# Latent attention loop: transposes two units behind the scores, with three buffers of probabilities

### Which function is being tuned?

```python
q_hk = (hidden_q @ Wq.T).reshape(b, s, H, K)
q_big = jnp.einsum('bshk,hkq->bshq', q_hk, w_kc_q)
kv_rope = kv_c * cos[None] + _rotate_half(kv_c) * sin[None]
q_r = jnp.einsum('bshq,hqr->bhsr', q_big, W_qr)
k_r = jnp.einsum('bld,hdr->bhlr', kv_rope, W_kr)
scores = jnp.einsum('bhsr,bhlr->bhsl', q_r, k_r)
attn = jax.nn.softmax(scores, axis=-1)
ctx_c = jnp.einsum('bhsl,bld->bhsd', attn, kv_rope)
ctx_lat = jnp.einsum('bhsd,hkd->bshk', ctx_c, w_kc_kv)
out = ctx_lat.reshape(b, s, H * K) @ Wo.T
```

### What does the change do?

The transposes of a unit are put two units behind its scores, the probabilities get a third buffer, and the order on TensorE becomes scores, transposes, slice of contexts. The contexts of a group start one unit later, and the transposes of the last units and one more slice go behind the loop. To make room, `cT` is placed in memory that an earlier stage held. VectorE's and ScalarE's order inside a unit stays, with their copies two units behind.

```diff
--- before.py
+++ after.py
@@ -1460,6 +1460,9 @@
         self.wfold = hold.place("mla_wfold", [P, PAIRS, KD, 2 * L])
         self.rot = hold.place("mla_rot", [P, LEN])
         self.kv = hold.place("mla_kv", [P, self.LT, L])
+        spot = hold.next
+        self.cT = hold.place("mla_cT", [P, PAIRS, SEQ])
+        hold.next = spot
         self.wide = hold.place("fold_wide", [P, 2, WIDE_W])
         half = (LEN + 1) // 2
         self.cuts = [slice(0, half), slice(half, LEN)]
@@ -1626,6 +1629,7 @@
 
     UNITS, PER = HEADS * C, 4
     HALF = UNITS // 2
+    BEHIND = 2
 
     def __init__(self, nc, m, ctx, LEN, held):
         self.nc, self.m, self.LEN = nc, m, LEN
@@ -1649,9 +1653,9 @@
             return ctx.enter_context(nc.sbuf_tensor(f"mla_{name}", shape, F32))
         self.nh, self.nm = sb("nh", [P, 2, 2]), sb("nm", [P, 2])
         self.ss, self.tot, self.rec = sb("ss", [P, 2, 3]), sb("tot", [P, 2]), sb("rec", [P, 2])
-        self.prob, self.q2 = sb("prob", [P, 2, LEN]), sb("q2", [P, HEADS, SEQ])
+        self.prob, self.q2 = sb("prob", [P, self.BEHIND + 1, LEN]), sb("q2", [P, HEADS, SEQ])
         self.PT = sb("PT", [P, 2, LT, self.PER * P])
-        self.cT = sb("cT", [P, PAIRS, SEQ])
+        self.cT = held.cT
 
     def place(self, u):
 
@@ -1702,11 +1706,11 @@
                                       self.rot[part, at:at + width], start=True, stop=True).then_inc(self.s_sc, 1)
 
     def transposes(self, pe, v):
-        nc, m, prob = self.nc, self.m, self.prob
+        nc, m, prob = self.nc, self.m, self.prob[:, v % (self.BEHIND + 1), :]
         pe.wait_ge(self.s_pn, v + 1)
         if v:
             pe.wait_ge(self.s_pa, 2 * v)
-        nc.tensor.transpose(m.bank[0:self.LAST, 4, 0:P], prob[:, v % 2, P * (self.LT - 1):self.LEN],
+        nc.tensor.transpose(m.bank[0:self.LAST, 4, 0:P], prob[:, P * (self.LT - 1):self.LEN],
                             m.ident[:, 0, :]).then_inc(self.s_tr, 1)
         for n, tiles in enumerate(self.FULL):
             if n == 0 and v:
@@ -1715,7 +1719,7 @@
                 pe.wait_ge(self.s_pd, 2 * v + 1)
             for a, lt in enumerate(tiles):
                 last = nc.tensor.transpose(m.bank[:, 4 + (n + 1) % 3, P * a:P * a + P],
-                                           prob[:, v % 2, P * lt:P * lt + P], m.ident[:, 0, :])
+                                           prob[:, P * lt:P * lt + P], m.ident[:, 0, :])
             last.then_inc(self.s_tr, 1)
 
     def context(self, pe, p, tiles):
@@ -1754,23 +1758,21 @@
             self.scores(pe, u)
             if u + 1 < len(self.JOBS):
                 self.queries(pe, u + 1)
-            turn = u - self.PER - 1
-            if u == 5 * self.PER + 1:
+            if u >= self.BEHIND:
+                self.transposes(pe, u - self.BEHIND)
+            turn = u - self.PER - self.BEHIND
+            if turn == 4 * self.PER:
                 self.outputs(pe, 0, range(PAIRS), 7)
-            elif u == 5 * self.PER + 2:
-                self.transposes(pe, u - 1)
+            elif turn == 4 * self.PER + 1:
                 self.context(pe, 4, self.SLICES[0])
                 self.context(pe, 4, self.SLICES[1])
-                continue
             elif turn >= 0:
                 self.context(pe, turn // self.PER, self.SLICES[turn % self.PER])
-            if u:
-                self.transposes(pe, u - 1)
 
     def gpsimd_unit(self, pool, u):
         pool.wait_ge(self.s_rc, u + 1)
-        self.nc.gpsimd.tensor_scalar(self.prob[:, u % 2, :], self.prob[:, u % 2, :], self.rec[:, u % 2:u % 2 + 1], 1.0,
-                                     ALU.mult, ALU.mult).then_inc(self.s_pn, 1)
+        prob = self.prob[:, u % (self.BEHIND + 1), :]
+        self.nc.gpsimd.tensor_scalar(prob, prob, self.rec[:, u % 2:u % 2 + 1], 1.0, ALU.mult, ALU.mult).then_inc(self.s_pn, 1)
 
     def copy(self, act, v, n):
         act.wait_ge(self.s_tr, 4 * v + n + 2)
@@ -1786,31 +1788,33 @@
                                   ACT.Copy).then_inc(self.s_ctc, 1)
 
     def scalar_units(self, act, second_norm):
-        nc, m, prob, ss, CUT, MID, WIDE = self.nc, self.m, self.prob, self.ss, self.CUT, self.MID, self.WIDE
-        for u in range(self.UNITS + 1):
+        nc, m, ss, CUT, MID, WIDE = self.nc, self.m, self.ss, self.CUT, self.MID, self.WIDE
+        for u in range(self.UNITS + self.BEHIND):
+            prob = self.prob[:, u % (self.BEHIND + 1), :]
             if u == 1:
                 second_norm(act)
             if u < self.UNITS:
                 act.wait_ge(self.s_nm, u + 1)
-                if u >= 2:
-                    act.wait_ge(self.s_tr, 4 * u - 4)
+                if u > self.BEHIND:
+                    act.wait_ge(self.s_tr, 4 * (u - self.BEHIND))
                 bias = self.nm[:, u % 2:u % 2 + 1]
-                nc.scalar.activation(prob[:, u % 2, 0:CUT].rearrange("p (b n) -> p b n", b=2), m.bank[:, 0:2, 0:self.Q4],
+                nc.scalar.activation(prob[:, 0:CUT].rearrange("p (b n) -> p b n", b=2), m.bank[:, 0:2, 0:self.Q4],
                                      ACT.Exp, bias=bias, accum_out=ss[:, u % 2, 0:1]).then_inc(self.s_ex, 1)
-                nc.scalar.activation(prob[:, u % 2, CUT:MID], m.bank[:, 2, 0:WIDE],
+                nc.scalar.activation(prob[:, CUT:MID], m.bank[:, 2, 0:WIDE],
                                      ACT.Exp, bias=bias, accum_out=ss[:, u % 2, 1:2]).then_inc(self.s_ex, 1)
-                nc.scalar.activation(prob[:, u % 2, MID:self.LEN], m.bank[:, 3, 1:WIDE],
+                nc.scalar.activation(prob[:, MID:self.LEN], m.bank[:, 3, 1:WIDE],
                                      ACT.Exp, bias=bias, accum_out=ss[:, u % 2, 2:3]).then_inc(self.s_ex, 1)
                 if u + 1 < len(self.JOBS):
                     self.scalar_queries(act, u + 1)
-            if u:
-                v = u - 1
+            if u >= self.BEHIND:
+                v = u - self.BEHIND
                 if v >= 2 * self.PER:
                     act.wait_ge(self.s_pv, v // self.PER - 1)
                 self.copy(act, v, 1)
                 self.copy(act, v, 2)
-            if u > self.PER and u % self.PER == 0:
-                self.context_out(act, u // self.PER - 2)
+            turn = u - self.PER - self.BEHIND
+            if turn >= 0 and turn % self.PER == self.PER - 1:
+                self.context_out(act, turn // self.PER)
 
     def vector_unit(self, dve, u, second_norm=None):
         nc, m, PT = self.nc, self.m, self.PT
@@ -2408,7 +2412,7 @@
 
 
     LN2, LN3, LN4, OWN5, OWN6 = [("ln2", t) for t in range(C)], [("ln3", t) for t in range(C)], [("ln4", t) for t in range(C)], ("ln5", OWN), ("ln6", OWN)
-    HALF = 5 * LatentLoop.PER + 1
+    HALF = 5 * LatentLoop.PER + LatentLoop.BEHIND
     UNITS = LatentLoop.UNITS
     with nc.Block() as block:
         @block.sync
@@ -2432,6 +2436,8 @@
                 norms.tensor(pe, LN2[1], 6)
                 norms.wait(pe, LN2[1])
             loop.tensor_units(pe, second_norm)
+            loop.transposes(pe, UNITS - 2)
+            loop.context(pe, 6, loop.SLICES[2])
             loop.context(pe, 6, loop.SLICES[3])
             pe.wait_ge(loop.s_ex, 3 * UNITS)
             loop.outputs(pe, 1, range(4), 0)
@@ -2532,7 +2538,7 @@
             heads.wait(dve, 0)
             norms.vector_stats(dve, LN2[1])
             loop.vector_unit(dve, 0, lambda dve: norms.vector_apply(dve, LN2[1]))
-            for u in range(1, UNITS + 1):
+            for u in range(1, UNITS + loop.BEHIND):
                 loop.vector_unit(dve, u)
                 if u == HALF:
                     loop.add(dve, 0, 7)
```

### What did one profiled run look like?

One profiled execution on the slowest core, in us unless ns is written; L12 is line 12 of the kernel. 1 busy time (PEld: TensorE's weight loads), 2 busy tenths in 40 slices (PEclk: granted clock), 3 DMA queues, 4 the chain that ended last, 5 costly groups with the idle time before them and its releaser, 6 DMA issues. The chain is left out here.

```text
span 717.6 us, 16648 instructions; the slowest of 8 cores (711.7 to 717.6 us)
## 1 busy us (share of the span) xinstructions
PE 649.7 (91%) x6836; PEld 502.7 (70%) x6836; DVE 435.7 (61%) x939; ACT 343.2 (48%) x783; POOL 187.7 (26%) x189
## 2 busy tenths in 40 slices
PE   2988998999899988989995999999999998789998
PEld 2766886888788886878883665656566796556765
DVE  1698888787978887825545776666675136442111
ACT  2856661575338652432423667666566215442221
POOL 1042007310551016423152232332333002231211
PEclk9999999999999999978997899999999998979999
DMA  5124000600042201935007500000000199002600
GB/s 173 58 80 157 4 3 23 216 3 4 1 160 79 68 27 23 288 107 152 3 1 221 175 1 1 1 1 1 1 1 1 48 322 352 10 1 76 254 1 8
DMA packets 13099, 55.71 MB, mean 78 GB/s; under 512 B 2592, under 2 KB 6304, under 8 KB 8928
## 3 DMA queue, kind: packets, MB, share of 16 engines
q1 hardware_dynamic: 12880, 54.39, 23.3%
q10 hardware_dynamic: 144, 0.26, 0.1%
HBM read 54.46 MB, written 0.13 MB: 76 GB/s over the span
## 5 line engine op out<-in xcount | busy, mean ns | idle before, releaser
L1257 DVE SCALAR_TENSOR_TENSOR dn_ct<-dn_raw,dn_cw,dn_ct 128x256 f32<-128x256 f32 x192 | 87.9, 524 | 0.7 <-ACT dn_ct L1064 0.5
L1772 POOL TENSOR_SCALAR mla_prob<-mla_prob,mla_rec 128x1601 f32<-128x1601 f32 x32 | 51.4, 1605 | 115.0 <-DVE mla_rec L1848 115.0
L1822 DVE TENSOR_REDUCE mla_nh<-bank 128x1 f32<-128x800 f32 x64 | 60.6, 987 | 13.0 <-PE bank L1701 12.8
L780 PE MATMUL bank<-xnT,dn_w 128*128 128x256 f32 x256 | 63.5, 400 | 2.6 <-DVE dn_AT L1301 1.0
L1701 PE MATMUL bank<-mla_rot,mla_q 64*128 64x400 f32 (+1 forms) x256 | 57.0, 558 | 3.5 <-ACT xnT L216 2.5
L1798 ACT ACTIVATE mla_prob<-bank,mla_nm 128x800 f32<-128x800 f32 x32 | 29.7, 929 | 59.9 <-DVE mla_nm L1825 59.9
L780 PEld LDWEIGHTS bank<-xnT,dn_w 128*128 128x128 f32 x256 | 49.3, 199 | 10.8 <-issue 2.6
L1735 PE MATMUL bank<-mla_PT,mla_kv 128*64 128x256 f32 (+1 forms) x416 | 51.1, 386 | 2.0 <-ACT mla_cT L1784 2.0
L1717 PE MATMUL bank<-ident,mla_prob 128*128 128x128 f32 x384 | 48.4, 274 | 2.9 <-DVE mla_PT L1837 2.8
L1735 PEld LDWEIGHTS bank<-mla_PT,mla_kv 128*64 128x64 f32 (+1 forms) x416 | 28.4, 136 | 27.3 <-issue 11.6
L1717 PEld LDWEIGHTS bank<-ident,mla_prob 128*128 128x128 f32 x384 | 44.4, 145 | 4.2 <-DVE mla_PT L1837 4.1
(11 more groups left out here) (278 smaller groups left out, 1393.7 us busy)
## 6 DMA issues: line engine op xcount, KB each, us to landing
moe_ring<-in_m_w SPq DMA_DIRECT2D x16, 1152.0 KB, 16.2
dn_w<-in_dn_w SPq DMA_DIRECT2D x3, 2048.0 KB, 9.4
dn_wz<-in_dn_wz SPq DMA_DIRECT2D x4, 1024.0 KB, 9.1
dn_wo<-in_dn_wo SPq DMA_DIRECT2D x4, 1024.0 KB, 10.0
fold_square<-in_mla_square SPq DMA_DIRECT2D x4, 768.0 KB, 6.4
fold_wide<-in_mla_wide SPq DMA_DIRECT2D x4, 640.0 KB, 5.1
dn_w<-in_dn_w SPq DMA_DIRECT2D x2, 1024.0 KB, 10.6
fold_low<-in_mla_low SPq DMA_DIRECT2D x1, 1536.0 KB, 8.4
```

Of the source, the lines that this page charges most:

```text
L780: last = nc.tensor.matmul(m.bank[:, bank, SEQ * a:SEQ * a + SEQ], w[:, k, 2 * hf + a, HW * ch:HW * ch + HW], m.xnT[:, k, :], start=(k == 0 ...
L1257: t.scalar_tensor_tensor(out=ct[s][:, ch, j], in0=raw[:, ch, j, i:i + SEQ], scalar=cw[s][:, j, ch, i:i + 1], in1=ct[s][:, ch, j], op0=ALU. ...
L1772: self.nc.gpsimd.tensor_scalar(self.prob[:, u % 2, :], self.prob[:, u % 2, :], self.rec[:, u % 2:u % 2 + 1], 1.0, ALU.mult, ALU.mult).then ...
L1822: nc.vector.tensor_reduce(self.nh[:, u % 2, half:half + 1], m.bank[:, 2 * half:2 * half + 2, 0:width], mybir.AxisListType.XY, ALU.max, neg ...
```

### How long did it take before?

| what | value |
|---|---|
| median of 3 runs | 722.22 us |
| the profiled execution's own time | 719.4 us |
| its span (slowest core) | 717.6 us |
| spans of the cores | 711.7 to 717.6 us |
| TensorE busy | 649.7 us, 91% |
| VectorE busy | 435.7 us, 61% |
| ScalarE busy | 343.2 us, 48% |
| GpSimd busy | 187.7 us, 26% |
| TensorE busy from 470 to 490 us | 19.61 of 20.00 us, granted clock 1.00 |
| scores of the latent loop, first and last start | 385.5 and 549.6 us |

### What did the forecast say?

TensorE bounds the latent loop, working 19.61 of every 20 us. Added waits of 19 us, less about 2 for outputs and 3 for the start, plus 3 for the tail: net +17, less a little, 738 us; range 730 to 744.

### What happened to the run time?

New time over old: 1.030, so slower.

| | before | after |
|---|---|---|
| median of 5 runs each | 724.27 us | 744.86 us |
| ratio after to before | | 1.030, 95% interval 1.0273 to 1.0327 |
| profiled execution's own time | 719.4 us | 743.21 us |
| its span (slowest core) | 717.6 us | 741.4 us |
| TensorE busy | 649.7 us, 91% | 654.2 us, 88% |

The change made the kernel 3.0% slower, about 21.7 us. The medians contain a few disturbed runs; the ratio leaves them out. The last line of the table is read on each core as the distance between the first start of the scores' matmuls and the last start of the addition to `x`. It grew by 20.9 us, while the busy time of every engine over the whole kernel moved by less than 5 us. The cores agree on it within 1 us before and within 1.8 us after, while the spans of the cores differ by 5.9 and 6.5 us.

The account below looks back on a forecast made before the run.

Parts of the forecast that it names:

- the third set of four transposes: TensorE's transposes in each unit: due 2.66 us after the scores begin, held by VectorE's last-tile copy until 3.53, a 0.87 us loss.
- The unit with a slice of four tiles: Latent loop, unit whose slice of contexts has four tiles: ends at 5.94 us instead of 5.62.
- The sum: Latent loop: four units lose 3 x 0.87 + 0.32 = 2.9 us; the 26 units from the seventh on, 19 us.
- the unit with the outputs: Latent loop, unit containing the outputs: gives back about 2 us of old waits.
- the start: First units, where queries stand between: win about 3 us as scores no longer queue behind transposes.
- the tail: End of the loop: pays 3 us for one unit of transposes and contexts moved there.
- for records that may hide slack: Last deduction from the net +17 us: a little less, giving 738 us.
- the copies of a group get a unit more before the contexts read them: Contexts on TensorE: copies get one more unit of time, which helps remove TensorE's short waits.

### Why was the prediction right in direction and too small?

**The main cause, shown.** The changed kernel is slower because, with the transposes right behind the scores, the third set of four transposes waits in every unit for VectorE's copy of the last tile, which shares bank 4 with it and stands behind two reductions and a minimum. The wait is 0.69 us in a steady unit and 20.4 us in the profile after, against 2.8 us before. Three runs show it. With the last tile moved behind the slice and into bank 5, which takes the wait away and keeps the order, the loop from its first scores to its last residual addition fell from 203.5 to 187.5 us. With the slice put back ahead of the transposes it fell to 187.0. With the wait made longer by 0.59 us it rose to 221.3, and the kernel to 761.87 us. TensorE's granted clock is 1.00 in the steady units before and after. Of the 20.9 us that the loop lost, about 16.5 are this wait and 4.4 are the distance of two units. The memory of the change is no part of it: the kernel before with only the three buffers and the moved `cT` has the same 182.6 us for the loop as without them.

**The unit, right.** The prediction put the transposes' third set at 2.66 us behind the start of the scores, the end of VectorE's copy at 3.5, and the unit at 5.46 us in place of 4.59. The trace after has units of 5.46 us, with the copy ending at 3.38 and the set starting at 3.43 us. The unit with a slice of four tiles was put at 5.94 us; the trace has 5.89.

The time of a whole group was less exact. The sum took 4.59 us before for each of the three units with a slice of three, but they took 4.56, 4.75 and 4.59, so four units grew by 2.76 us (19.52 to 22.28) and not by 2.93. The seventh unit hid this: it now holds the first slice of four, which stood in the sixth before, and went from 4.56 to 6.20 us. Without the two units around the outputs, the units from the seventh on lost 17.9 us where the sum had 17.5; the two errors cancelled by luck.

TensorE's matmuls keep the order of the program, so the slice behind the transposes could not fill the gap: it starts 0.59 us after the held set. The Trainium skill, page "PSUM — Partial Sum Buffer", section "Engine vs sequencer instructions", says the same of TensorE, that matmuls start and complete in program order; this trace agrees.

**What the wait guards.** Only the first of the four transposes writes the columns in which the last tile lay. The Trainium skill, page "PSUM — Partial Sum Buffer", section "PSUM bank collisions raise a hardware error", says that two engines must be kept apart by bank and quadrant, and not by address. By that the other three could not be let ahead of the copy either. No run here shows it.

**The step that failed: the terms set beside the wait.** The forecast was +17 us, less a little, 738; the measured ratio makes it +21.7, and 744.86 us lies just above the upper end of 744. The mechanism of the wait and its size were right. What failed are three terms beside it: the unit with the outputs, the start and the tail. The sum had them at a gain of 0.5 us together, and they measured a loss of 3.1. These are medians of the cores:

- The unit with the outputs was to give back 2 us of old waits, which with the added waits of the two units around it makes a net gain of 0.5. These two took 14.37 us before and 14.69 after, a loss of 0.3: 0.9 us short.
- The first six units were to win 3 us. They took 36.38 us before and 35.23 after: 1.15 won, 1.85 short, the largest miss. The second and the sixth unit win 0.8 us each, the one rid of its transposes and the other of the first slice of contexts, and the third loses 0.4. In the third to fifth unit the transposes wait 0.71 to 0.83 us for the copy, behind the copies of the queries, as they did before.
- The tail was to pay 3 us for the moved unit. From the start of the last unit's scores to the contexts of the last group it took 11.75 us before and 16.32 after, 4.57 more. Of these 0.69 us are the wait inside the last unit, which the sum had among the units; the moved transposes and slice are 2.9, and 0.96 is a new wait, for ScalarE's copies of the unit before. So the tail pays 3.9 us, 0.9 more.

Together the three are 3.6 of the 3.9 us between 17 and the 20.9 that the loop lost. Nothing supported the last step, a deduction "for records that may hide slack": it went the wrong way. And the range stood too tightly around a sum in which no row had priced these three terms, each taken in favour of the change.

**What the change did bring.** The waits that it was able to remove were small. In the kernel before, contexts wait 2.0 us for ScalarE's copy to `cT`. Weight loads wait 5.2 us for GpSimd in the stretch from 412 to 549 us, but they overlap the matmuls, and only 0.3 us of it shows as a wait of TensorE's matmuls. The prediction said that the copies of a group get a unit more before the contexts read them. They do not: the transposes, and so the copies, also come a unit later. With the distance of two units and the old order the contexts' wait is the 2.0 us of before, and only the new order, which puts a unit's transposes ahead of the slice, takes it away. The groups of the contexts in the kernel before, with the distance alone, and in the changed kernel:

```profile
L1735 PE MATMUL bank<-mla_PT,mla_kv 128*64 128x256 f32 (+1 forms) x416 | 51.1, 386 | 2.0 <-ACT mla_cT L1784 2.0
...
L1739 PE MATMUL bank<-mla_PT,mla_kv 128*64 128x256 f32 (+1 forms) x416 | 50.9, 385 | 2.0 <-ACT mla_cT L1788 2.0
...
L1739 PE MATMUL bank<-mla_PT,mla_kv 128*64 128x256 f32 (+1 forms) x416 | 50.9, 386 | 0.0
```

The kernel with only the distance of two units, and the old order, stayed 4.4 us behind the kernel before in the loop. In the median of the cores its first six units win 1.15 us, the seventh, with the first slice of four, loses 1.0, and the tail pays 4.6, of which 1.9 is the wait for ScalarE's copies. So the start gives back next to nothing, and the tail is the price.

**Open.** The ratio makes the loss 21.7 us (19.7 to 23.6), the loop 20.9. Whether up to 1 us lies ahead of the loop is not settled: the loop starts at 384.0 us on average over the cores in the profile before, and at 385.9 to 388.9 us in all those of kernels with the moved memory, but the kernel with nothing but that memory moved was 0.19% slower with an interval from -0.17 to +0.55%.

### What carries over to other kernels?

When an instruction is moved earlier on a full engine, look up not only what it reads but which bank it writes, and who must have emptied that bank: the release can stand far back in the order of another engine. A slice of other work that looks like filler may be what hides such a release; keep it there, or give the late piece another bank. Charge the tail in full for each stage of added distance, and ask which copies the tail's first instruction now waits for. Count the start by its work: what leaves one of the first units often stands in the next.

### What did the runs show of the hardware?

Nothing of the chip itself was unexpected. Two figures are of use. With the copy of a 65-row tile ending at 481.33 us, the held transposes started at 481.38, and in the third unit before the change at 404.97 for a copy that ended at 404.92: 0.05 us from the end of a VectorE instruction to the start of a TensorE instruction that waits for it. And idle gaps of 0.69 us in every unit of 5.46 us left TensorE's granted clock at 1.00 from 430 to 560 us, and so did gaps of 1.28 us in every unit of 6.06 us from 430 to 590 us.
